# Two sets of scales in a two-layer recurrence on Trainium2: the first 32 steps scaled from their own input

## The chip, the cores and the metric

The kernel runs on all 8 cores of one Trainium2 chip. Each core works on its own 16 rows of the batch and there is no exchange between them. The metric is the device time of the slowest core, in microseconds (us); lower is better.

A core has five engines with a queue each: TensorE (PE; its weight loads are shown as PEld), VectorE (DVE), ScalarE (ACT), GpSimd (POOL) and SyncE (SP). Each works through its own list of instructions strictly in order; a wait on a semaphore holds all that stands behind it on that engine.

## What is computed

x is 128 x 128 x 512 (batch, steps, features), all in float32. Two recurrences run over the 128 steps, the second over the result of the first:

```python
# layer 0, per step t, from h = cond
gate = sigmoid(h @ Wh.T + x[t] @ Wz.T + b0)
h    = tanh(h * (1 - alpha) + gate * x[t]);   x1[t] = x[t] + h
# layer 1, per step t, from g = cond
g    = tanh(x1[t] @ Wx + b1 + g @ Wh1);       out[t] = x1[t] + g
```

## The kernel before

**Numbers.** The four 512 x 512 weights and all that they are multiplied with are split into two float16 parts, hi and lo; three products (hi*hi, hi*lo, lo*hi) are summed in PSUM. So that float16 holds them, every tensor is first multiplied by a power of two. A layer has one set of scales: `C_X` for its input, `C_REC` for its recurrent weights, `SCALE` for the bias, `UNSCALE` for the sum. They are found on the chip from the largest |x| over all steps and from the largest row norm of each weight (sums of squares on ScalarE, a turn of the column to a row on TensorE, a maximum and some exponent arithmetic on VectorE, a spread back to 128 partitions by TensorE).

**Groups.** `FIRST` holds layer 0's input and recurrent weights and the start state; `IN1` and `REC1` hold layer 1's two weights. A group gives an early scale for its tensors (`find_caps`, `find_early`, `take_early`).

**The start.** SyncE issues the loads in this order: layer 0's two weights (1 MB each, in halves), layer 1's input weights, x (4 MB in nine pieces), layer 1's recurrent weights. ScalarE issues the start state, alpha and six rows of bias. ScalarE squares the weights, rounds layer 0's input weights, scales up and rounds layer 1's (`grow_w`, L398), and after the scales rounds layer 0's recurrent weights (`round_w`). VectorE takes the peak of each piece of x (`find_x_peak_part`, L543), then `find_x_cap` (L549), `find_scales` (L564) and `take_scales` (L582), and cuts the low parts of the weights (`cut_w`, L586). GpSimd splits the bias into three bfloat16 rows (`split_bias`, L736) and cuts the low part of layer 1's input weights (`cut_grown`, L752). TensorE turns and spreads small tiles and runs filler products (`keep_warm`, L235) between them.

**The slots.** `slots()` (L179) lists 136 slots. Slot t holds step t of layer 0 and step t - 8 of layer 1; slots 0 to 7 have layer 0 alone, the last eight layer 1 alone. In each slot TensorE does the recurrent products of layer 0 (`first_product`), a part of the input products of the next chunk (`input_products`; chunks of 8 steps in layer 0, of 4 in layer 1) and the recurrent products of layer 1. VectorE sums the parts out of PSUM (`sum_parts`, L627 and L630), combines gate and leak (`gate_input`, L640), cuts the low part of the new state (`cut_h`, L648) and of a piece of two steps' input (`cut_piece`, L655). ScalarE does sigmoid, tanh and the rounding to the high part (L463, L469, L474, L484, L488, L412). GpSimd does the leak, the pairing of x and the two residual sums. Layer 1's recurrent weights are prepared inside slots 0 to 6: sum of squares in `TURN1` = 0, scales in `SPREAD1` = 1 and `TAKE1` = 2, rounding and cutting from `ROUND1` = 3 on, a quarter a slot. In VectorE's list this work stands at the end of a slot, behind `cut_h` of layer 0 and ahead of `cut_piece`.

Of the kernel before, what the change touches and what calls it, by code (L numbers as in the profile page):

```python
# [13 lines left out]
P = 128  # L14
CORES = 8
DMA_INC = 16
WARM = 8
# [22 lines left out]
TURN1, SPREAD1, TAKE1, ROUND1 = 0, 1, 2, 3  # L40


GROUPS = FIRST, IN1, REC1 = range(3)
GROUP_SIZE = (3, 1, 1)

W_IN, W_REC, COND = range(3)
C_X, C_REC, UNSCALE, SCALE = range(4)
BIAS_ROWS = (0, 32, 64)


def cond_recurrences(nc, x, cond, wz, wh0, wx, wh1, b0, alpha, b1, out):
# [5 lines left out]
    X_ENDS = [*range(0, T, 16), T - 8, T]  # L57
# [13 lines left out]
    with ExitStack() as ctx:  # L71
# [9 lines left out]
        def per_layer(make, name, *args):  # L81
# [12 lines left out]

        ident = sb("ident", [P, P])
        ones_row = sb("ones_row", [1, P])
        ones_wide = sb("ones_wide", [P, P])

        squares = sb("squares", [P, K * K * P // W_PARTS], BF16)
        square_parts, square_sum, top, field, caps, early_exp, early_bits, early = (  # L100
            [sb(f"{name}{n}", [rows, GROUP_SIZE[n], *more], dt) for n in GROUPS]
            for name, rows, more, dt in (("square_parts", P, (W_PARTS,), F32), ("square_sum", P, (), F32), ("top", 1, (), F32),
                                         ("field", 1, (), I32), ("caps", 1, (), F32), ("early_exp", 1, (), I32),
                                         ("early_bits", 1, (), I32), ("early", P, (), F32)))
        x_peak_parts = sb("x_peak_parts", [P, len(X_ENDS) - 1])
        x_peak = sb("x_peak", [P, 1])
        x_top = sb("x_top", [1, 2])
        x_field = sb("x_field", [1, 2], I32)
        x_cap = sb("x_cap", [1, 2])
        set_signs = sb("set_signs", [1, 4])  # L110
        set_offset = per_layer(sb, "set_offset", [1, 4])
        sums = per_layer(sb, "sums", [1, 3])
        set_exp = per_layer(sb, "set_exp", [1, 4], I32)
        set_bits = per_layer(sb, "set_bits", [1, 4], I32)
        scales = per_layer(sb, "scales", [P, 4])
        inverse, from_first = sb("inverse", [P, 1]), sb("from_first", [P, 1])

        b_rows = per_layer(sb, "b_rows", [P, K * P])
        b_part = per_layer(sb, "b_part", [P, K * P], BF16)
        b_rest = per_layer(sb, "b_rest", [P, K * P])  # L120
        b_stat = per_layer(sb, "b_stat", [P, K * P], BF16)
        scale_row = per_layer(sb, "scale_row", [P, P], BF16)
# [13 lines left out]
        acc0 = [[bank(f"acc0_{half}{par}")[:, :].rearrange("p (n g t b) -> p n g t b", n=2, g=2, b=B)  # L136
                 for par in range(2)] for half in range(2)]
# [15 lines left out]
        cond_loaded, alpha_loaded, b_zeroed, b_loaded = (sem(n) for n in ("cond_loaded", "alpha_loaded", "b_zeroed", "b_loaded"))  # L153
        x_loaded = [sem(f"x_loaded{n}") for n in range(len(X_ENDS) - 1)]
        w_loaded = [[[sem(f"w_loaded{la}{which}{n}") for n in range(W_PARTS)] for which in range(2)] for la in range(2)]
        b_step, scale_row_made = per_layer(sem, "b_step"), per_layer(sem, "scale_row_made")
        square_part_made, square_made, squares_turned, cap_step, early_step, early_sent, early_made = (
            [sem(f"{name}{n}") for n in GROUPS] for name in (
                "square_part_made", "square_made", "squares_turned", "cap_step", "early_step", "early_sent", "early_made"))
        w_grown = sem("w_grown")  # L160
# [3 lines left out]
            sem(n) for n in ("x_peak_part_made", "x_peak_made", "x_turned", "x_step"))  # L164
        w_hi_made, w_lo_made = ([[sem(f"{n}{la}{which}") for which in range(2)] for la in range(2)]
# [68 lines left out]
        def _(pe):  # L234
# [610 lines left out]
```

## Time and profile before

| | us |
|---|---|
| median of 3 runs (lowest, highest) | 373.4 (373.2, 373.58) |
| the profiled execution: its time | 375.98 |
| its span on the slowest core, core 7 (other cores 367.9 to 373.6) | 374.0 |
| core 7, busy: PE / DVE / ACT / POOL | 323.5 / 255.5 / 248.2 / 134.4 |

All rows below are of core 7 in that one execution; times are us from the start of its span. In a row of the timeline stand the start, the length, the engine, the line of the kernel, the operation, the output tile, `<-`, the input tiles, the shapes and a count (neighbouring equal instructions are merged); in brackets the idle time of the engine just before and what ended it. In a row of the stretches stand the stretch, its length, the busy time and number of instructions of each engine, the clock granted to TensorE as a share of 2.4 GHz, the busy share of the DMA engines and GB/s. In a row of the groups stand line, engine, operation, tiles, shapes and count, then the busy time in us and the mean ns of one, then idle time before.

### The profile page before, as it was taken

How to read it: one execution, taken by the hardware profiler on the slowest of the kernel's cores; microseconds unless marked ns; L12 is line 12 of the kernel's file. 1: busy time of each engine (PE TensorE's matmuls, PEld its weight loads, DVE VectorE, ACT ScalarE, POOL GpSimd, SP SyncE). 2: the span in 40 equal slices, each digit the busy share in tenths (PEclk: the TensorE clock that was granted, in tenths of full speed). 3: DMA queues.
4: the chain of work that ended last, by engine and by line, in shares of the span. 5: the costliest groups of instructions: out<-in, count | busy, mean ns of one | idle time of the engine just before them, and what ended most of it. 6: DMA issues, size and time to landing. Idle time of an engine off the chain costs nothing.

```text
span 373.6 us, 23120 instructions; the slowest of 8 cores (367.9 to 374.0 us)
## 1 busy us (share of the span) xinstructions
PE 323.5 (87%) x9947; PEld 310.5 (83%) x9947; DVE 255.7 (68%) x1231; ACT 248.2 (66%) x1178; POOL 134.4 (36%) x350
## 2 busy tenths in 40 slices
PE   0105657899999999999999999999999999999873
PEld 0002545799999999999999999999999999999873
DVE  0297657777777777777777777777777777666521
ACT  4652525577777777777777777777777777776621
POOL 3532027333333333333333333333333333333210
PEclk9999665699999999999999999999999999996665
DMA  7993000000000000000000000000000000000000
GB/s 155 294 329 126 1 2 3 4 5 31 6 31 8 27 10 27 9 25 14 25 12 24 15 21 18 12 23 11 28 10 29 9 29 6 33 4 31 5 32 28
DMA packets 5298, 14.10 MB, mean 38 GB/s; under 512 B 838, under 2 KB 1094, under 8 KB 5196
## 3 DMA queue, kind: packets, MB, share of 16 engines
q1 hardware_dynamic: 4896, 12.59, 10.8%
q8 instruction: 77, 1.26, 1.4%
q14 instruction: 25, 0.20, 0.2%
q10 hardware_dynamic: 300, 0.05, 0.1%
HBM read 8.44 MB, written 4.19 MB: 34 GB/s over the span
## 4 chain that ended last, share of the span: by engine, by line
PE 80%; DVE 9%; DMA 4%; ACT 3%; issue 2%; SPq 1%; ACTq 0%; POOLq 0%; POOL 0%; DVEq 0%
PE acc L301 27%; PE acc L291 26%; PE acc L274 16%; PE acc L276 8%; DMA x_in<-x 4%; PE acc L271 3%; DVE x_peak_parts L545 2%; ACT h L469 1%; DVE z L627 1%; PE gate L237 1%; DVE arg L640 1%; SPq L218 1%; DVE h_parts L648 1%; DVE w_lo_rec L588 1%; DVE w_lo_in L588 1%
## 5 line engine op out<-in xcount | busy, mean ns | idle before, releaser
L291 PE MATMUL acc<-h_parts,w_lo_rec 128*128 128x16 f16 x4096 | 160.2, 170 | 10.0 <-ACT h_parts L474 5.3
L301 PE MATMUL acc<-h_parts,w_hi_rec 128*128 128x32 f16 x4096 | 155.9, 178 | 0.3
L627 DVE TENSOR_REDUCE z<-acc 128x64 f32<-128x128 f32 (+1 forms) x381 | 93.3, 246 | 83.3 <-PE acc L301 62.4
L291 PEld LDWEIGHTS acc<-h_parts,w_lo_rec 128*128 128x128 f16 x4096 | 136.0, 97 | 14.4 <-ACT h_parts L474 7.3
L301 PEld LDWEIGHTS acc<-h_parts,w_hi_rec 128*128 128x128 f16 x4096 | 130.2, 97 | 0.8 <-DVE h_parts L648 0.2
L274 PE MATMUL acc<-x_parts,w_hi_in 128*128 128x128 f16 (+1 forms) x768 | 124.0, 248 | 0.0
L276 PE MATMUL acc<-x_parts,w_lo_in 128*128 128x64 f16 (+1 forms) x768 | 113.6, 210 | 0.0
L758 POOL TENSOR_TENSOR x_leaked<-h,leak 128x64 f32<-128x64 f32 x127 | 43.5, 343 | 180.6 <-DVE h_parts L648 180.5
L274 PEld LDWEIGHTS acc<-x_parts,w_hi_in 128*128 128x128 f16 x768 | 73.6, 102 | 3.0
L276 PEld LDWEIGHTS acc<-x_parts,w_lo_in 128*128 128x128 f16 x768 | 73.5, 102 | 0.0
L463 ACT ACTIVATE gate<-z 128x32 f32<-128x32 f32 x256 | 51.0, 201 | 33.5 <-DVE z L627 14.4
L648 DVE SCALAR_TENSOR_TENSOR h_parts<-h,h_parts 128x64 f16<-128x64 f32 (+1 forms) x381 | 64.1, 195 | 7.7 <-ACT h_parts L488 4.4
L469 ACT ACTIVATE h<-arg 128x32 f32<-128x32 f32 x256 | 51.6, 231 | 25.2 <-DVE arg L640 24.4
L640 DVE TENSOR_TENSOR_SCAN arg<-gate,x_leaked 128x64 f32<-128x64 f32 x256 | 63.2, 287 | 1.8 <-ACT gate L463 1.4
L484 ACT ACTIVATE h<-z 128x64 f32<-128x64 f32 x128 | 32.8, 257 | 36.4 <-DVE z L627 35.4
L474 ACT ACTIVATE h_parts<-h 128x32 f16<-128x32 f32 x254 | 45.1, 222 | 0.0
L271 PE MATMUL acc<-scale_row,b_stat 128*128 128x64 bf16 (+1 forms) x192 | 39.0, 203 | 5.3 <-DVE x_parts L598 3.1
L805 POOL TENSOR_TENSOR outs<-x,h 128x128 f32<-128x128 f32 x64 | 29.2, 456 | 37.3 <-DVE h_parts L648 34.4
L488 ACT ACTIVATE h_parts<-h 128x64 f16<-128x64 f32 x127 | 32.6, 257 | 4.0
L792 POOL TENSOR_TENSOR x<-x_in,h 128x128 f32<-128x128 f32 x64 | 28.9, 452 | 1.8 <-ACT h L469 1.8
L271 PEld LDWEIGHTS acc<-scale_row,b_stat 128*128 128x128 bf16 x192 | 18.8, 98 | 6.2 <-issue 5.2
L655 DVE SCALAR_TENSOR_TENSOR x_parts<-x,scales,x_parts 128x128 f16<-128x128 f32 x64 | 22.6, 352 | 0.0
(89 smaller groups left out, 164.7 us busy)
## 6 DMA issues: line engine op xcount, KB each, us to landing
out<-outs SPq DMA_DIRECT2D x15, 256.0 KB, 2.2
x_in<-x SPq DMA_DIRECT2D x7, 512.0 KB, 15.7
w_rec<-wh SPq DMA_DIRECT2D x4, 512.0 KB, 15.2
w_in<-wz SPq DMA_DIRECT2D x2, 512.0 KB, 6.1
w_in<-wx SPq DMA_DIRECT2D x2, 512.0 KB, 12.2
x_in<-x SPq DMA_DIRECT2D x2, 256.0 KB, 19.5
out<-outs SPq DMA_DIRECT2D x1, 192.0 KB, 1.9
b_rows<-b ACTq DMA_DIRECT2D x6, 2.0 KB
```

Source lines behind the costliest of these rows:

```text
L271: nc.tensor.matmul(acc[:, 0], b_stat[layer][:, cols], scale_row[layer][:, :CHUNK[layer] * B], start=first, stop=False, skip_group_check=True)
L274: nc.tensor.matmul(acc, w_hi[layer][W_IN][:, k, cols], x_parts[:, :, :, k, :], start=False, stop=False, skip_group_check=True)
L276: mm = nc.tensor.matmul(acc[:, 0], w_lo[layer][W_IN][:, k, cols], x_parts[:, 0, :, k, :], start=False, stop=False, skip_group_check=True)
L291: mm = nc.tensor.matmul(acc[:, 0, at, :], w_lo[layer][W_REC][:, k, g * P:(g + 1) * P], h_parts[layer][:, k, 0, :], start=first and step == ...
L301: mm = nc.tensor.matmul(acc[:, :, at, :], w_hi[layer][W_REC][:, k, g * P:(g + 1) * P], h_parts[layer][:, k, :, :], start=False, stop=k == ...
L463: nc.scalar.activation(gate[n][:, :, :, 1], z[0][:, of(ks), :], ACT.Sigmoid, scale=unscale[0]).then_inc(gate_made, 1)
L469: nc.scalar.activation(h[0][:, t % 4, of(ks), :], arg0[:, of(ks), :, 1], ACT.Tanh).then_inc(h_made[0], 1)
L474: nc.scalar.activation(h_parts[0][:, of(ks), 0, :], h[0][:, t % 4, of(ks), :], ACT.Copy, scale=STATE).then_inc(hi_made[0], 1)
L627: nc.vector.tensor_reduce(z[layer][:, of(ks), :], acc(chunk), AXIS.X, ALU.add).then_inc(z_made[layer], 1)
L640: nc.vector.tensor_tensor_scan(arg0[:, ks].rearrange("p k b two -> p (k b two)"), gate[n].rearrange("p k b two -> p (k b two)"), x_leaked[ ...
L648: nc.vector.scalar_tensor_tensor(h_parts[layer][:, of(ks), 1, :], h[layer][:, step % 4, of(ks), :], STATE, h_parts[layer][:, of(ks), 0, :] ...
L758: nc.gpsimd.tensor_tensor(x_leaked[:, step % 4, :, :, 1], state, leak[:, :].unsqueeze(2).broadcast_to([P, K, B]), ALU.mult).then_inc(leake ...
```

## The change

- **Two sets of scales.** Steps 0 to 31 (`EPOCH` = 32) use scales made from the peak of their own x, later steps a second set made from the peak of all x. The peaks of x are taken in pieces of 8 steps: four before the loop, the other twelve in slots 0 to 9 (`PEAKS`). The second set is found in slots 9 to 11 (`EPOCH_TURN` = 10). In slots 12 to 15 (layer 0) and 16 to 19 (layer 1) VectorE multiplies the four halves of the hi and lo recurrent weights by the ratio of the two scales into `w_later`, which steps from 32 on use.
- **The bias as columns.** Two DMAs load the biases as columns of 128 x 4; VectorE splits them (`split_bias`), TensorE turns them into rows (`turn_bias`), ScalarE copies them to `b_stat`. This stands first on each of these engines. GpSimd splits no bias any more.
- **Layer 1's weights in the first slots.** Both of layer 1's weights are loaded behind the first 32 steps of x. Its input weights are scaled, rounded and cut in slots 0 to 4 (rounding on ScalarE straight from the loaded weights, cutting on VectorE in quarters; GpSimd has no part in it), its recurrent weights in slots 0 to 7.
- The recurrent weights of layer 0 have a group of their own, `REC0`, whose cap is found behind `FIRST`'s early scales. The filler products are 2 + 4 + 3 + 3 instead of 8 + 2 + 3. The second chunk's cut (`cut_first(1)`) is done ahead of slot 0.

The core of the diff ("..." marks what is left out):

```diff
-TURN1, SPREAD1, TAKE1, ROUND1 = 0, 1, 2, 3
+EPOCH, EPOCH_TURN = 32, 10
+SQUARES_REC1, TURN_IN1, TURN_REC1, ROUND_IN1, ROUND_REC1 = 0, 0, 2, 2, 5
+PEAKS = (2, 2, 1, 1, 1, 1, 1, 1, 1, 1)
+RESCALE = (12, 16)
...
 # SyncE
             load_w(0, W_REC, wh0)
-            load_w(1, W_IN, wx)
             for n, (begin, end) in enumerate(zip(X_ENDS, X_ENDS[1:])):
+                if begin == EPOCH:
+                    load_w(1, W_IN, wx)
+                    load_w(1, W_REC, wh1)
                 sp.dma_start(x_in[:, begin:end], x[:, begin:end]).then_inc(x_loaded[n], DMA_INC)
-            load_w(1, W_REC, wh1)
...
 # TensorE, start
+            for layer in range(2):
+                turn_bias(layer)
+            pe.wait_ge(b_made, 2)
+            turn_squares(FIRST)
+            spread_early(FIRST)
             keep_warm(2)
+            turn_squares(REC0)
+            keep_warm(4)
+            turn_x_peak(0)
             keep_warm(3)
+            spread_set(0, 0)
+            keep_warm(3)
...
 # TensorE, at the end of a slot
+                if at == TURN_IN1:
+                    turn_squares(IN1)
+                if at == TURN_IN1 + 1:
+                    spread_early(IN1)
+                if at == TURN_REC1:
                     turn_squares(REC1)
+                if at == TURN_REC1 + 1:
+                    spread_set(1, 0)
+                if at == EPOCH_TURN - 1:
+                    turn_x_peak(1)
+                if at == EPOCH_TURN:
+                    for layer in range(2):
+                        spread_set(layer, 1)
+                if at == EPOCH_TURN + 1:
+                    for layer in range(2):
+                        pe.wait_ge(scales_made[layer], 2)
...
 # ScalarE, start
+            for layer, src in enumerate((b0, b1)):
+                act.dma_start(b_in[:, layer * K:(layer + 1) * K], src).then_inc(b_loaded, DMA_INC)
+            for layer in range(2):
+                act.wait_ge(b_turned, layer + 1)
+                nc.scalar.activation(b_stat[layer][:, :], b_turned_rows[layer], ACT.Copy).then_inc(b_made, 1)
+            for n in range(SQUARE_PARTS[FIRST]):
+                sum_weight_squares(FIRST, 0, W_IN, n)
             act.wait_ge(cond_loaded, DMA_INC)
+            for n in range(SQUARE_PARTS[FIRST]):
+                sum_squares(FIRST, COND, n, h_init[:, of(HALVES[n])])
+            sum_weight_squares(REC0, 0, W_REC, 0)
             act.wait_ge(early_made[FIRST], 1)
+            round_w(0, W_IN, 0, early[FIRST][:, W_IN:W_IN + 1], W_PARTS)
+            sum_weight_squares(REC0, 0, W_REC, 1)
+            round_w(0, W_IN, 1, early[FIRST][:, W_IN:W_IN + 1], W_PARTS)
+            sum_weight_squares(IN1, 1, W_IN, 0)
+            load_scales(0, 0)
...
 # ScalarE, in a slot, ahead of layer 1's tanh
+                if SQUARES_REC1 <= at < SQUARES_REC1 + 2:
+                    for n in range(2):
+                        sum_weight_squares(REC1, 1, W_REC, 2 * (at - SQUARES_REC1) + n)
+                if ROUND_IN1 <= at < ROUND_IN1 + 2:
+                    for n in range(2):
+                        round_w(1, W_IN, 2 * (at - ROUND_IN1) + n, early[IN1][:, 0:1], W_PIECES)
...
+                if at == EPOCH_TURN + 1:
+                    for layer in range(2):
+                        load_scales(layer, 1)
...
 # VectorE
+            def rescale_w(layer, n):
+                dve.wait_ge(ratio_step[layer], 2)
...
+                nc.vector.tensor_scalar(w_part(w_later[layer][n // 2], n % 2), w_part((w_hi, w_lo)[n // 2][layer][W_REC], n % 2),
+                                        ratio[layer][:, :], None, ALU.mult).then_inc(w_later_made[layer], 1)
+            def split_bias():
+                dve.wait_ge(b_loaded, 2 * DMA_INC)
+                for n in range(BIAS_PARTS):
+                    left = b_rest[:, n - 1] if n else b_in[:, :]
+                    nc.vector.tensor_copy(b_part[:, n], left).then_inc(b_step, 1)
...
+            split_bias()
             sum_parts_of_squares(FIRST)
             find_caps(FIRST)
             find_early(FIRST)
             add_input_cap(0)
...
+            first_state(0)
+            sum_parts_of_squares(REC0)
+            cut_w(0, W_IN, 0, early[FIRST][:, W_IN:W_IN + 1], W_PARTS)
+            find_caps(REC0)
+            add_state_cap(0)
+            for n in range(EPOCH // PEAK):
+                find_x_peak_part(n)
+                if n == 1:
+                    cut_w(0, W_IN, 1, early[FIRST][:, W_IN:W_IN + 1], W_PARTS)
+            find_x_peak(0)
+            find_x_cap(0)
+            find_scales(0, 0)
...
 # VectorE, at the end of a slot, between cut_h(0, t) and cut_piece
+                if at == TURN_IN1 + 1:
+                    find_caps(IN1)
+                    find_early(IN1)
+                    add_input_cap(1)
...
+                if at == TURN_REC1 + 1:
                     find_caps(REC1)
                     add_state_cap(1)
+                    find_scales(1, 0)
...
+                if ROUND_IN1 < at <= ROUND_IN1 + 2:
+                    for n in range(2):
+                        cut_w(1, W_IN, 2 * (at - ROUND_IN1 - 1) + n, early[IN1][:, 0:1], W_PIECES)
+                if ROUND_REC1 < at <= ROUND_REC1 + 2:
+                    for n in range(2):
+                        cut_w(1, W_REC, 2 * (at - ROUND_REC1 - 1) + n, scales[1][0][:, C_REC:C_REC + 1], W_PIECES)
+                if at == ROUND_REC1 + 2:
+                    first_state(1)
+                for n in peaks_of(at):
+                    find_x_peak_part(n)
+                if at == EPOCH_TURN - 1:
+                    find_x_peak(1)
+                if at == EPOCH_TURN:
+                    find_x_cap(1)
+                    for layer in range(2):
+                        find_scales(layer, 1)
+                if at == EPOCH_TURN + 1:
+                    for layer in range(2):
+                        take_scales(layer, 1)
+                    for layer in range(2):
+                        find_ratio(layer)
+                        fill_scale_row(layer, 1)
+                for layer in range(2):
+                    if 0 <= at - RESCALE[layer] < 4:
+                        rescale_w(layer, at - RESCALE[layer])
+                for piece in pieces_of(at):
                     cut_piece(*piece)
...
 # GpSimd
-            for n in range(len(BIAS_ROWS)):
-                split_bias(0, n)
-            for n in range(W_PARTS):
-                cut_grown(1, W_IN, n)
...
-                    if 1 <= t <= len(BIAS_ROWS):
-                        split_bias(1, t - 1)
```

## Rows read from the trace of the kernel before

**Rows 1.** Stretches: the steady part, all engines (PE, PEld, DVE, ACT, POOL)

```profile
74.50:335.00 260.50, 260.47 (x8634) 257.48 (x8630) 195.25 (x998) 196.61 (x996) 98.81 (x279) 1.00 0.05 18
```

**Rows 2.** Timeline, VectorE, slots 0, 1, 7 and the first sum of slot 8

```profile
44.01 0.36 DVE L630 TENSOR_REDUCE z_first<-acc 128x32 f32<-128x64 f32 x2 [2.91 <-PE acc L301]
...
46.43 0.75 DVE L598 SCALAR_TENSOR_TENSOR x_parts<-x_in,scales,x_parts 128x512 f16<-128x512 f32 x1
...
51.42 0.27 DVE L502 TENSOR_REDUCE top<-acc 1x1 f32<-1x128 f32 x1
...
53.55 0.16 DVE L579 TENSOR_SCALAR set_bits<-set_exp 1x4 int32<-1x4 int32 x1
...
68.95 0.34 DVE L627 TENSOR_REDUCE z<-acc 128x32 f32<-128x64 f32 x2
...
70.67 0.75 DVE L588 SCALAR_TENSOR_TENSOR w_lo_rec<-w_rec,scales,w_hi_rec 128x512 f16<-128x512 f32 x1
71.33 0.38 DVE L655 SCALAR_TENSOR_TENSOR x_parts<-x,scales,x_parts 128x128 f16<-128x128 f32 x1
71.64 0.34 DVE L627 TENSOR_REDUCE z<-acc 128x32 f32<-128x64 f32 x2
```

**Rows 3.** Timeline, VectorE, the start

```profile
13.66 0.16 DVE L495 TENSOR_REDUCE square_sum<-square_parts 128x3 f32<-128x6 f32 x1 [12.39 <-ACT squares L387]
...
17.28 0.16 DVE L541 COPY early<-gate 128x3 f32<-128x3 f32 x1 [0.47 <-PE gate L248]
...
32.30 0.16 DVE L552 TENSOR_REDUCE x_peak<-x_peak_parts 128x1 f32<-128x9 f32 x1
33.73 0.28 DVE L554 TENSOR_REDUCE x_top<-gate 1x1 f32<-1x128 f32 x1 [1.27 <-PE gate L253]
...
35.91 0.16 DVE L584 COPY scales<-gate 128x4 f32<-128x4 f32 x1 [0.41 <-PE gate L257]
```

**Rows 4.** Timeline, ScalarE and its queue (ACTq), the start

```profile
1.25 0.37 ACTq L426 DMA_DIRECT2D alpha_in<-alpha  x1
...
12.48 1.06 ACT L387 ACTIVATE squares<-w_rec 128x1024 bf16<-128x1024 f32 x1
...
36.95 2.56 ACT L376 ACTIVATE w_hi_rec<-w_rec,scales 128x512 f16<-128x512 f32 x4 [4.80 <-DVE scales L584]
```

**Rows 5.** DMA issues: count, KB each, us from issue to landing

```profile
alpha_in<-alpha ACTq DMA_DIRECT2D x1, 2.0 KB, 7.2
```

**Rows 6.** Timeline, GpSimd: the first bias row, and the leak twice

```profile
12.46 0.61 POOL L747 CAST b_part<-b_rows 65x512 bf16<-65x512 f32 x1 [9.07 <-DMA b_rows<-b]
...
63.60 0.29 POOL L758 TENSOR_TENSOR x_leaked<-h,leak 128x64 f32<-128x64 f32 x1
...
65.46 0.73 POOL L758 TENSOR_TENSOR x_leaked<-h,leak 128x64 f32<-128x64 f32 x1 [1.33 <-DVE h_parts L648]
```

**Rows 7.** Timeline, TensorE, three columns turned to rows

```profile
13.97 0.80 PE L243 MATMUL gate<-ident,square_sum 128*1 128x128 f32 x3 [13.97 <-DVE square_sum L495]
```

**Rows 8.** Groups by line and form, VectorE, the whole span

```profile
L588 DVE SCALAR_TENSOR_TENSOR w_lo_in<-w_in,early,w_hi_in 128x1024 f16<-128x1024 f32 x2 | 2.5, 1263 | 0.0
...
L545 DVE TENSOR_REDUCE x_peak_parts<-x_in 128x1 f32<-128x512 f32 x2 | 1.3, 663 | 0.0
...
L593 DVE TENSOR_SCALAR x_parts<-x_in,scales 128x512 f16<-128x512 f32 x1 | 0.5, 485 | 0.0
```

**Rows 9.** Timeline, VectorE, one slot of the steady part

```profile
130.77 0.52 DVE L627 TENSOR_REDUCE z<-acc 128x32 f32<-128x64 f32 x2
...
132.47 0.28 DVE L648 SCALAR_TENSOR_TENSOR h_parts<-h,h_parts 128x32 f16<-128x32 f32 x2
...
133.11 0.53 DVE L627 TENSOR_REDUCE z<-acc 128x32 f32<-128x64 f32 x2
```

**Rows 10.** Stretches, TensorE alone, around the scales of layer 1

```profile
52.00:54.00 2.00, 0.24 (x2) 0.98 0.00 0
54.00:56.00 2.00, 1.21 (x34) 0.50 0.00 0
```

More of the change, by code:

```diff
@@ L100, in cond_recurrences @@
+        squares = sb("squares", [P, K * K * P // 2], BF16)
         square_parts, square_sum, top, field, caps, early_exp, early_bits, early = (
             [sb(f"{name}{n}", [rows, GROUP_SIZE[n], *more], dt) for n in GROUPS]
-            for name, rows, more, dt in (("square_parts", P, (W_PARTS,), F32), ("square_sum", P, (), F32), ("top", 1, (), F32),
+            for name, rows, more, dt in (("square_parts", P, (4,), F32), ("square_sum", P, (), F32), ("top", 1, (), F32),
                                          ("field", 1, (), I32), ("caps", 1, (), F32), ("early_exp", 1, (), I32),
@@ L120, in cond_recurrences @@
-        b_rest = per_layer(sb, "b_rest", [P, K * P])
-        b_stat = per_layer(sb, "b_stat", [P, K * P], BF16)
-        scale_row = per_layer(sb, "scale_row", [P, P], BF16)
+        cap_sums = per_layer(sb, "cap_sums", [1, 2])
+        sums, set_exp, set_bits, scales, scale_row = (
+            [[sb(f"{name}{la}{e}", shape, dt) for e in range(2)] for la in range(2)] for name, shape, dt in (
+                ("sums", [1, 2], F32), ("set_exp", [1, 4], I32), ("set_bits", [1, 4], I32), ("scales", [P, 4], F32),
+                ("scale_row", [BIAS_PARTS, P], BF16)))
@@ L210, in nth_piece, with epoch_of, squares_before, peaks_of @@
             return n + 1 - (0 if layer else 2 * CHUNK[0] // PIECE)
+        def epoch_of(step):
+            return int(step >= EPOCH)
+        def squares_before(group):
+            return sum(GROUP_SIZE[n] * SQUARE_PARTS[n] for n in range(group))
+        def peaks_of(at):
+            first = EPOCH // PEAK + sum(PEAKS[:at])
+            return range(first, first + PEAKS[at]) if at < len(PEAKS) else ()
         block = ctx.enter_context(nc.Block())
@@ L357, in _ @@
                 if t is not None:
+                    if t == EPOCH:
+                        pe.wait_ge(w_later_made[0], 4)
                     first_product(t)
@@ L573, in find_scales @@
+                nc.vector.tensor_tensor(sums[layer][epoch][:, 1:2], sums[layer][epoch][:, 0:1], cap_sums[layer][:, 0:1],
                                         ALU.min).then_inc(step, 1)
-                dve.wait_ge(step, 2)
+                dve.wait_ge(step, done + 2)
                 dve.wait_ge(signs_set, 2)
-                nc.vector.scalar_tensor_tensor(set_exp[layer][:, :], set_signs[:, :], sums[layer][:, 1:2],
+                nc.vector.scalar_tensor_tensor(set_exp[layer][epoch][:, :], set_signs[:, :], sums[layer][epoch][:, 1:2],
@@ L655, in cut_piece @@
                 nc.vector.scalar_tensor_tensor(parts[layer][:, chunk % 2, 1, at], (x1 if layer else x_in)[:, steps],
-                                               scales[layer][:, C_X:C_X + 1], parts[layer][:, chunk % 2, 0, at],
+                                               scales[layer][epoch_of(steps.start)][:, C_X:C_X + 1],
+                                               parts[layer][:, chunk % 2, 0, at],
                                                ALU.mult, ALU.subtract).then_inc(x_lo_made[layer], 1)
```

363 lines of the change are left out of this document (162 added, 201 removed).

## The prediction

> **What bounds the kernel now.** I read the cores first, then the busy time by stage, then the order of time on each engine at the start, the first eight slots, and last a slot of the steady part. All rows are of core 7, the slowest (374.0 us). From 74.5 to 335 us TensorE is busy 260.47 of 260.5 us [rows 1]; its instructions are not changed in number or shape, so nothing is to be won there, only lost where another engine makes it wait. What can move is the part before: the start up to the first sum of step 0 at 44.01, and slots 0 to 7, from there to 71.64, 27.63 us [rows 2]. At the start VectorE reads all of x for its peak; that ends at 32.30, the scales are out at 35.91 + 0.16 = 36.07 [rows 3]. In slots 0 to 7 only layer 0 runs, and from slot 2 on VectorE sets the pace: in slot 7 the sum starts at 68.95, the added work at 70.67, and the next sum follows that work without a gap at 71.64 [rows 2]. So a slot lasts 1.72 us (a chain that alternates between VectorE and ScalarE) plus whatever VectorE is given behind it.
>
> **The start.** It no longer waits for all of x, but gets a longer chain ahead. The two bias loads stand directly behind alpha's on ScalarE's queue; alpha, issued at 1.25, takes 7.2 us to land [rows 4, 5], so I put the second bias at 9.2. Bounds: alpha's own 8.45, and the 12.46 at which GpSimd had its bias rows [rows 6]. VectorE's first work is now the split, six dependent operations of 0.2 (33.73 to 35.91 holds eight such and TensorE's spread) [rows 3]: 10.4. TensorE turns four columns where three took 0.80 [rows 7], 1.1 and some 0.2 of handing over: 11.7; the second layer's four are done at 12.7. ScalarE copies two rows of 512 at 0.64 each (four pieces in 2.56) [rows 4]: 13.3. Only now come the squares: a weight half starts at 12.48 and its sum at 13.66, so 1.2 each [rows 3, 4]; two of them, and 0.7 for the start state (estimate, between nothing and two weight halves): 16.4, against 13.66 before. From there to the early scales took 13.66 to 17.44 [rows 3]; one column less to turn and to reduce saves 0.4: 19.8. Then ScalarE rounds the first half (1.2, between the 1.06 of a square and two quarters of 0.64) and squares the second recurrent half (1.2) [rows 4]: 22.2, and VectorE, which waits for that, does in order the cut of a half (1.26 [rows 8], 1.2 in a row, since operations overlap by some 0.07: 70.67 + 0.75 against 71.33 [rows 2]), the recurrent cap (0.8), two peaks of 8 steps (0.66 each [rows 8], 0.6 in a row), a cut and two peaks: 27.8. The way from the peak to the scales took 32.30 to 36.07, but 0.8 of it (estimate) was TensorE still warming: the top of x came only at 33.73 [rows 3]; 3.0 without: scales at 30.9, **5.2 us earlier**. It is ScalarE and VectorE that set this, not x: the first 32 steps are 1 MB behind 2 MB of weights, where before 3 MB of weights stood ahead of x. By the bounds of the bias load alone the gain is 2 to 6.
>
> **Slots 0 to 7.** What VectorE is given, each in a row: peak 0.6, cut of a quarter 0.66 (70.67 to 71.33), cut of a piece 0.31 (71.33 to 71.64) [rows 2]. The eight small operations of the layer's cap and scales take 51.42 to 53.71, 2.29 [rows 2]; layer 1's input weights need five such, 1.1 (1.0 to 1.4).
> - Slot 0: the first has two more sums, 2.42 to its added work (44.01 to 46.43 [rows 2]); sum, two peaks, a piece: 1.6. 4.0.
> - Slot 1: caps and exponent 1.1, offsets 0.25, two peaks: 4.3.
> - Slot 2: TensorE turns a column ahead of the next step, 0.3 + 0.3 + a step's products of 1.0 (estimate), which outlasts VectorE's 1.2: 3.4.
> - Slot 3: 2.29, two quarters of the input weights (on GpSimd before the loop until now), a peak: 5.9.
> - Slot 4: scales and scale row 0.45, two quarters, peak, piece: 4.4. Slot 5: peak, two pieces: 2.95.
> - Slot 6: two quarters, peak, piece: 3.95. Slot 7: the same and the first state, 0.6: 4.5.
>
> Sum 33.4 against 27.63: **5.8 us later** (4.2 to 8, by the small chains and the overlap). ScalarE's added squares and roundings, two of some 0.65 in a slot, start behind its own step and end before the next sum, so I cost them at nothing; were VectorE's work gone, they would show. What is taken away is in the 27.63: the wait of layer 0's input products for the second chunk and GpSimd's split of layer 1's bias.
>
> **Slots 8 to 19.** Here the slot is 2.34 (130.77 to 133.11), and from the end of layer 0's cut (132.75) to the next sum are 0.36, which a piece's cut of 0.31 to 0.35 fills [rows 9]. So about 0.3 more per slot is free, the rest counts (slack 0.1 to 0.4, estimate).
> - Slot 8: a peak, 0.5 (0.3 to 0.6).
> - Slot 9: TensorE must turn the peak column before step 10: 0.6 + 0.15 on VectorE, 0.4, then the products, where they now overlap: 1.6.
> - Slot 10: four operations for x's cap and eight for the scales of both layers, 12 at 0.2 to 0.29 [rows 2, 3]: 2.4 to 3.4, taken as 2.7, and TensorE stands behind with its two spreads, then the whole of step 11: 3.7 (3.0 to 4.4).
> - Slot 11: ScalarE loads four registers ahead of layer 1's tanh; two took 36.07 to 36.95 [rows 3, 4], so 1.8, and tanh, rounding and a piece follow before layer 0's next gate: 2.1 (1.4, VectorE's share, to 2.6).
> - The clock: with TensorE busy 0.24 us of 52 to 54 the granted clock was still 0.98, and then 0.50 (1.2 of 2.4 GHz) from 54 [rows 10]. The hole of slot 10 is as long, so I count two slots at the low clock, 1.5 (0 to 4).
> - Eight rescales of 128x1024, f16: no row shows one. From below a tensor_scalar of half the size, 0.485; from above the 1.26 of the two-input cut of that size [rows 8]. I take 0.5, near the first, as it is the same kind of operation: 0.2 over the slack, 1.6 (0 to 7).
>
> Together **11.0 us later** (5.5 to 16). The Trainium skill (VectorE: DVE Perf Modes, The perf-mode tier table) has tensor_scalar on 16-bit data at twice the rate of 32-bit data; by its figures a rescale would be an estimated 0.35 to 0.42 and the sum about 1 lower. No run here shows it yet.
>
> **Sum.** -5.2 + 5.8 + 11.0 = +11.6: the profiled execution, 375.98 with its 2.0 around the span, goes to 387.6. It is 0.7% above the median of 373.4; on that, **385.0**.
>
> **Rivals.**
> - *The slots hide the work (faster).* At the low clock TensorE's products take longer, and it, not VectorE, could set slots 0 to 11. Then only TensorE's wait in slot 10 stays: -5.2 + 3.7 = -1.5, 371.9. It is faster as soon as slots 0 to 19 lose less than 5.2. Against it: the sums follow VectorE's work without a gap [rows 2]. 0.07.
> - *GpSimd and VectorE exclude each other.* GpSimd's leak takes 0.29 alone and 0.73 where VectorE cuts weights [rows 6]. The rescale stands where GpSimd starts its leak; if VectorE then loses that 0.44 in each of eight slots: +3.5, 388.5. The Trainium skill (SBUF — State Buffer, SBUF: two separate sides) says that the port pair is held exclusively for a whole instruction, by the engine that starts first; by that rule the loser could be either. 0.16.
> - *The start gains what it is meant to.* If the bias lands with or before alpha and ScalarE's chain is off the path, the start is 12 earlier, not 5.2, with x's landing as its limit: 378.2. Against it: alpha's 7.2. 0.12.
> - *The bias lands as late as before*, at 12.46: +3.3, 388.3. 0.10.
>
> My forecast keeps 0.55. The cases from 378.2 to 388.5 hold 0.93; with the bounds of the rescale and the clock I take **378 to 391**, which leaves out the first rival and mishaps above. Faster by over 0.2% (what this measurement can tell): 0.07; within 0.2%: 0.02; slower: 0.91.
>
> **What would show it.** In the profile after: the first square of a weight on ScalarE near 13, not 6 to 8; scales of layer 0 near 31; slot 3 near 6 us and slot 0 to 8 some 33; TensorE idle close to 3 us in slot 10 and the low clock behind it; rescales of 0.4 to 0.6; from slot 20 the 2.34 of before. I am wrong if the scales are out by 25, if sums in slots 3 to 7 start with VectorE idle ahead, or if slots 9 to 12 keep 2.34.

## The result and the profile after

| | us |
|---|---|
| before: median of 4 runs on the same chip | 373.3 (372.91 to 373.58) |
| after: median of 4 runs | 423.48 (423.36 to 423.82) |
| ratio | 1.1347, interval 1.1327 to 1.1366 |
| forecast, with its range | 385.0 (378 to 391) |

The change costs 50 us, where 11.6 were forecast. To see where they lie I cut the span of both traces at the first sum of slots 0, 8 and 20 (the rows of VectorE's sums, as in [rows 2] for before); "forecast" adds the terms of the prediction to before. Each column is the slowest core of its kernel; the kernels of the later columns are the experiments below. A few executions of a kernel are slower as a whole; the ratios leave them out. The ratios of the experiments go by runs of before beside them, with medians of 374.2.

| stage, us | before | forecast | after | 128 bias rows in after | v2 | v4 |
|---|---|---|---|---|---|---|
| start, to the first sum | 44.01 | 38.8 | 45.12 | 42.78 | 34.13 | 36.23 |
| slots 0 to 7 | 27.63 | 33.4 | 32.00 | 31.87 | 31.99 | 28.74 |
| slots 8 to 19 | 28.59 | 39.6 | 39.47 | 36.68 | 36.68 | 29.87 |
| slot 20 to the end | 273.77 | 273.8 | 305.41 | 273.57 | 273.90 | 275.06 |
| span | 374.0 | 385.6 | 422.0 | 384.9 | 376.7 | 369.9 |

31.6 of the 48 us by which the span grew lie behind slot 20, where I had put nothing. The page of after, its first lines and one of its groups (columns as in the groups of before):

```profile
span 422.0 us, 23222 instructions; the slowest of 8 cores (418.0 to 422.0 us)
...
PE 370.3 (88%) x9959; PEld 336.1 (80%) x9959; DVE 263.6 (62%) x1281; ACT 249.0 (59%) x1184; POOL 118.7 (28%) x328
...
L316 PE MATMUL acc<-scale_row,b_stat 3*128 3x64 bf16 (+1 forms) x192 | 40.9, 213 | 3.2 <-DVE x_parts L757 1.8
```

The stretch from 150 to 300 us, after (columns as in [rows 1]):

```profile
150.00:300.00 150.00, 150.00 (x4416) 141.74 (x4415) 100.52 (x514) 102.11 (x513) 50.41 (x142) 1.00 0.06 18
```

TensorE is as busy as in [rows 1], every microsecond of it, but it does 4416 products in 150 us; the same stretch with the one edit of the first experiment has 4967. So a busy TensorE does less in the same time at the same granted clock (1.00). The slots show the rhythm. VectorE's timeline, after, the sums that open slots 29 and 37:

```profile
140.15 0.53 DVE L729 TENSOR_REDUCE z<-acc 128x32 f32<-128x64 f32 x2
...
161.22 0.53 DVE L729 TENSOR_REDUCE z<-acc 128x32 f32<-128x64 f32 x2
```

Eight slots in 21.07 us, 2.63 each (half of them 2.73, half 2.53), against 2.34 in [rows 9]. The reader finds the place by going through one slot of TensorE, product by product. After, products (PE):

```profile
200.73 0.35 PE L350 MATMUL acc<-h_parts,w_in 128*128 128x32 f16 x8
201.01 0.22 PE L316 MATMUL acc<-scale_row,b_stat 3*128 3x128 bf16 x1
201.17 0.28 PE L320 MATMUL acc<-x_parts,w_hi_in 128*128 128x256 f16 x1
201.29 0.22 PE L322 MATMUL acc<-x_parts,w_lo_in 128*128 128x128 f16 x1
```

After, weight loads (PEld) of the same stretch:

```profile
200.71 0.27 PEld L350 LDWEIGHTS acc<-h_parts,w_in 128*128 128x128 f16 x8
201.01 0.09 PEld L316 LDWEIGHTS acc<-scale_row,b_stat 3*128 3x128 bf16 x1
201.17 0.10 PEld L320 LDWEIGHTS acc<-x_parts,w_hi_in 128*128 128x128 f16 x1
```

L316 is the product of the bias. Its shape is `3*128`, three contraction rows, with 128 columns. Its weights are loaded at 201.01, when it starts itself, not under the products in front of it, and the next product, L320, and its weight load both start only at 201.17. The diff says so in three declarations which neither my excerpt nor my prediction has: `b_stat`, in which GpSimd had zeroed all rows but the three of the bias, `scale_row` and `ones_wide` shrink from 128 rows to `BIAS_PARTS` = 3 (the first experiment below undoes them).

The start and slots 9 to 12, after, by VectorE's timeline:

```profile
15.61 0.17 DVE L680 CAST b_part<-b_in 128x8 bf16<-128x8 f32 x1 [14.32 <-DMA b_in<-b]
...
36.58 0.16 DVE L657 COPY scales<-gate 128x4 f32<-128x4 f32 x1 [0.62 <-PE gate L295]
...
45.12 0.36 DVE L732 TENSOR_REDUCE z_first<-acc 128x32 f32<-128x64 f32 x2 [3.16 <-PE acc L350]
...
90.17 0.55 DVE L729 TENSOR_REDUCE z<-acc 128x32 f32<-128x64 f32 x2 [1.07 <-PE acc L350]
...
93.98 0.33 DVE L757 SCALAR_TENSOR_TENSOR x_parts<-x,scales,x_parts 128x128 f16<-128x128 f32 x1
94.25 0.34 DVE L729 TENSOR_REDUCE z<-acc 128x32 f32<-128x64 f32 x2
...
96.27 0.48 DVE L672 TENSOR_SCALAR w_in<-w_hi_rec,ratio 128x1024 f16<-128x1024 f16 x1
96.66 0.38 DVE L757 SCALAR_TENSOR_TENSOR x_parts<-x_in,scales,x_parts 128x128 f16<-128x128 f32 x1
```

ScalarE's timeline and the DMA issues of the start, after:

```profile
18.00 0.59 ACT L495 ACTIVATE b_stat<-gate 3x512 bf16<-3x512 f32 x1 [15.32 <-PE gate L301]
...
19.35 1.04 ACT L458 ACTIVATE squares<-w_in 128x1024 bf16<-128x1024 f32 x1
```

```profile
b_in<-b ACTq DMA_DIRECT2D x2, 2.0 KB, 11.7
alpha_in<-alpha ACTq DMA_DIRECT2D x1, 2.0 KB, 8.2
```

The bias lands at 15.6, 11.7 us behind its issue (the middle of the two loads), and all of the start hangs on it: the first square at 19.35, the scales at 36.58, the first sum at 45.12. On the eight cores the split starts between 12.64 and 15.61, and on each of them the scales' row stands 20.96 or 20.97 behind it. The sum of slot 11 waits 1.07 us for TensorE (90.17), whose products stood behind the spreads of slot 10.

### The profile page after: what moved, and what is told of

It reads as the page before. It is cut to its first block, busy times and chain, and to the rows that moved or that the text cites. A ratio compares the mean times of both kernels' runs of the same rounds, so it can differ in the third digit from the quotient of the medians.

```text
span 422.0 us, 23222 instructions; the slowest of 8 cores (418.0 to 422.0 us)
## 1 busy us (share of the span) xinstructions
PE 370.3 (88%) x9959; PEld 336.1 (80%) x9959; DVE 263.6 (62%) x1281; ACT 249.0 (59%) x1184; POOL 118.7 (28%) x328
## 4 chain that ended last, share of the span: by engine, by line
PE 79%; DVE 10%; ACT 4%; DMA 3%; issue 2%; ACTq 0%; POOLq 0%; POOL 0%; DVEq 0%
PE acc L350 24%; PE acc L340 22%; PE acc L320 18%; PE acc L322 7%; PE acc L316 6%; DMA b_in<-b 3%; DVE x_peak_parts L614 2%; ACT h L526 1%; DVE w_lo_in L689 1%; DVE z L729 1%; ACT squares L458 1%; DVE arg L742 1%; DVE h_parts L750 1%; DVE w_lo_rec L689 1%; DVE x_parts L757 1%
## 5 line engine op out<-in xcount | busy, mean ns | idle before, releaser
L320 PE MATMUL acc<-x_parts,w_hi_in 128*128 128x128 f16 (+1 forms) x768 | 128.9, 254 | 0.0
L340 PE MATMUL acc<-h_parts,w_in 128*128 128x16 f16 x3072 | 120.0, 170 | 4.8 <-ACT h_parts L557 3.9
L350 PE MATMUL acc<-h_parts,w_in 128*128 128x32 f16 x3072 | 116.9, 178 | 0.2
L322 PE MATMUL acc<-x_parts,w_lo_in 128*128 128x64 f16 (+1 forms) x768 | 117.1, 213 | 0.0
L340 PEld LDWEIGHTS acc<-h_parts,w_in 128*128 128x128 f16 x3072 | 101.9, 97 | 7.0 <-ACT h_parts L557 4.8
L350 PEld LDWEIGHTS acc<-h_parts,w_in 128*128 128x128 f16 x3072 | 97.6, 97 | 0.5 <-DVE h_parts L750 0.2
L320 PEld LDWEIGHTS acc<-x_parts,w_hi_in 128*128 128x128 f16 x768 | 73.6, 103 | 13.5
L322 PEld LDWEIGHTS acc<-x_parts,w_lo_in 128*128 128x128 f16 x768 | 74.8, 103 | 0.0
L340 PE MATMUL acc<-h_parts,w_lo_rec 128*128 128x16 f16 x1024 | 40.8, 171 | 3.5 <-ACT h_parts L531 3.2
L316 PE MATMUL acc<-scale_row,b_stat 3*128 3x64 bf16 (+1 forms) x192 | 40.9, 213 | 3.2 <-DVE x_parts L757 1.8
L340 PEld LDWEIGHTS acc<-h_parts,w_lo_rec 128*128 128x128 f16 x1024 | 35.0, 99 | 6.0 <-ACT h_parts L531 4.6
L350 PE MATMUL acc<-h_parts,w_hi_rec 128*128 128x32 f16 x1024 | 39.4, 180 | 0.0
```

The lines of the kernel that those rows point to most:

```text
L316: nc.tensor.matmul(acc[:, 0], b_stat[layer][:, cols], scale_row[layer][epoch_of(c * CHUNK[layer])][:, :CHUNK[layer] * B], start=first, sto ...
L320: nc.tensor.matmul(acc, w_hi[layer][W_IN][:, k, cols], x_parts[:, :, :, k, :], start=False, stop=False, skip_group_check=True)
L322: mm = nc.tensor.matmul(acc[:, 0], w_lo[layer][W_IN][:, k, cols], x_parts[:, 0, :, k, :], start=False, stop=False, skip_group_check=True)
L340: mm = nc.tensor.matmul(acc[:, 0, at, :], w_rec(layer, step, 1)[:, k, g * P:(g + 1) * P], h_parts[layer][:, k, 0, :], start=first and step ...
L350: mm = nc.tensor.matmul(acc[:, :, at, :], w_rec(layer, step, 0)[:, k, g * P:(g + 1) * P], h_parts[layer][:, k, :, :], start=False, stop=k ...
```

## Experiments

Theory, from the rows above: a product with few contraction rows between products with 128 costs TensorE some 0.2 us, because it neither takes its weights in beside the work ahead nor lets the next product do so. Against it: the slots are longer because VectorE or GpSimd got more work, or because of the second set of scales.

**128 bias rows in the changed kernel** (after_rows128).

```diff
-        ones_wide = sb("ones_wide", [BIAS_PARTS, P])
+        ones_wide = sb("ones_wide", [P, P])
-                ("scale_row", [BIAS_PARTS, P], BF16)))
+                ("scale_row", [P, P], BF16)))
-        b_stat = per_layer(sb, "b_stat", [BIAS_PARTS, K * P], BF16)
+        b_stat = per_layer(sb, "b_stat", [P, K * P], BF16)
...
+                act.wait_ge(b_zeroed, 2)
-                nc.scalar.activation(b_stat[layer][:, :], b_turned_rows[layer], ACT.Copy).then_inc(b_made, 1)
+                nc.scalar.activation(b_stat[layer][0:BIAS_PARTS, :], b_turned_rows[layer], ACT.Copy).then_inc(b_made, 1)
...
-                                        scales[layer][epoch][0:BIAS_PARTS, SCALE:SCALE + 1], None,
+                                        scales[layer][epoch][:, SCALE:SCALE + 1], None,
...
+                nc.gpsimd.memset(b_stat[layer][:, :], 0.0).then_inc(b_zeroed, 1)
```

> The changed kernel with one part undone: the bias products contract over 128 rows again (the three bias rows stand in a tile whose other rows are zero), as in the kernel before, instead of over 3. Theory R (the 3-row product holds TensorE up, about 0.2 us each, 192 of them): the steady slot goes from 2.63 back to 2.34 us and the time from 423.5 to about 389 (0.29 x 112 slots, and a little in slots 8 to 19). Rival W (the weights of the later steps, read from the place of the loaded ones, or the new waits make the slots longer): the slot stays at 2.63 and the time at 423.

385.89 us (two runs, 384.96 and 386.81), ratio to before 1.0299 (1.0173 to 1.0425). The page of this kernel, TensorE's line, and its stretches, the steady part and slots 10, 11, 12, 13 to 14 and 15 to 19:

```profile
PE 329.5 (86%) x9959; PEld 312.3 (81%) x9959; DVE 263.6 (68%) x1281; ACT 247.1 (64%) x1184; POOL 118.4 (31%) x330
```

```profile
150.00:300.00 150.00, 150.00 (x4967) 148.14 (x4964) 112.97 (x577) 114.07 (x578) 57.00 (x160) 1.00 0.06 19
81.21:87.26 6.05, 4.37 (x93) 4.05 (x90) 3.71 (x21) 1.76 (x9) 0.99 (x3) 0.50 0.01 3
87.26:91.13 3.87, 3.79 (x97) 3.55 (x94) 2.94 (x17) 1.24 (x7) 0.71 (x2) 0.50 0.02 4
91.13:93.81 2.68, 2.68 (x74) 2.14 (x73) 2.22 (x11) 2.12 (x12) 1.00 (x3) 0.82 0.00 0
93.81:98.93 5.12, 4.92 (x162) 4.68 (x158) 4.15 (x22) 3.38 (x18) 2.17 (x6) 1.00 0.02 5
98.93:111.33 12.40, 12.21 (x395) 11.61 (x392) 10.57 (x52) 8.44 (x45) 5.12 (x13) 1.00 0.08 26
```

Between 150 and 300 us TensorE is again busy all the time, with 4967 products; slot 20 to the end is 273.57 against 273.77 before. Everything else of the change is left in, so none of the loss behind slot 20 is due to it. The start of this kernel, VectorE's timeline, the landing of the bias, the scales and the first sum:

```profile
14.86 0.17 DVE L681 CAST b_part<-b_in 128x8 bf16<-128x8 f32 x1 [13.59 <-DMA b_in<-b]
...
35.81 0.16 DVE L658 COPY scales<-gate 128x4 f32<-128x4 f32 x1 [0.62 <-PE gate L295]
...
42.78 0.36 DVE L733 TENSOR_REDUCE z_first<-acc 128x32 f32<-128x64 f32 x2 [1.59 <-PE acc L350]
```

**3 bias rows in the kernel before** (before_rows3; the bias parts in rows 32 and 64 are left out of the product).

```diff
-                    nc.tensor.matmul(acc[:, 0], b_stat[layer][:, cols], scale_row[layer][:, :CHUNK[layer] * B],
+                    nc.tensor.matmul(acc[:, 0], b_stat[layer][0:3, cols], scale_row[layer][0:3, :CHUNK[layer] * B],
```

> The kernel before with one part of the change alone: the bias products contract over the first 3 rows only (two of the three bias parts, which stand in rows 32 and 64, are left out of the sum). Theory R: every slot that TensorE sets is 0.29 longer, so 373.3 becomes about 406. Rival W: no change, 373.

411.97 us, ratio 1.0995 (1.0876 to 1.1115), some 6 above the 406 expected: 37.8 us for 192 products, 0.197 each (0.17 to 0.22 by the interval). The slots are 2.73 and 2.53 here too. Layer 1 has one such product in each slot and layer 0 one in half of them, 1.5 on average, and (2.634 - 2.34) / 1.5 is 0.196: two ways to the same price. A slot with two of them is 0.39 longer, one with one 0.19.

**The bias product twice in a row** (after_bias_twice; the bias is added twice).

```diff
+                    for again in range(2):
-                    nc.tensor.matmul(acc[:, 0], b_stat[layer][:, cols],
+                        nc.tensor.matmul(acc[:, 0], b_stat[layer][:, cols],
...
-                                     start=first, stop=False, skip_group_check=True)
+                                         start=first and not again, stop=False, skip_group_check=True)
```

> The changed kernel with each bias product done twice in a row (so the bias is added twice). Theory S (the cost of a 3-row product is that of changing from 128 rows to 3 and back, once per group): the second costs only its own columns, 0.03 to 0.06 us, 192 of them: 423.5 becomes 430 to 436. Theory M (each 3-row product is slow by itself): another 0.2 us each, about 460.

431.16 us in the profiled execution, 7.7 above after. Eight slots last 21.54 us (sums at 155.02 and 176.56) against 21.07, so each of the twelve added products costs 0.04. TensorE's products in this kernel:

```profile
201.99 0.55 PE L351 MATMUL acc<-h_parts,w_in 128*128 128x32 f16 x16
202.47 0.23 PE L317 MATMUL acc<-scale_row,b_stat 3*128 3x64 bf16 x2
202.63 0.23 PE L321 MATMUL acc<-x_parts,w_hi_in 128*128 128x128 f16 x1
```

The pair of 64 columns each stands 0.16 ahead of L321, where a single one of 64 columns stands 0.13 ahead of L320 in after (199.65 and 199.78). The price is for the way into and out of the small shape, not for the small product itself.

**64 and 65 bias rows in the kernel before** (before_rows64 leaves out the third bias part, which lies in row 64; before_rows65 has `0:65` in the same places and leaves out nothing).

```diff
-                    nc.tensor.matmul(acc[:, 0], b_stat[layer][:, cols], scale_row[layer][:, :CHUNK[layer] * B],
+                    nc.tensor.matmul(acc[:, 0], b_stat[layer][0:64, cols], scale_row[layer][0:64, :CHUNK[layer] * B],
```

> The kernel before, with the bias product contracting over rows 0 to 63 of its 128-row operands (the third part of the bias, which lies in row 64, is left out). Theory A, the array is put into another layout when a product has at most 64 contraction rows, and each change back and forth empties it: as with 3 rows, steady slots of 2.73 and 2.53 instead of 2.34, about 410 us. Theory B, only very few rows cost (32 or fewer): 2.34, about 374. Theory C, what costs is any product that leaves rows of the array unused: as A here.

> The kernel before, with the bias product contracting over rows 0 to 64, which holds all three parts of the bias. Theory A (the layout changes at 64 rows and below): no cost, slots of 2.34, about 374 us. Theory B (32 or fewer rows): about 374 too. Theory C (any row count below 128): slots of 2.73 and 2.53, about 410.

64 rows: 414.62 us, ratio 1.1082 (1.1022 to 1.1142). 65 rows: 375.42, ratio 1.0034 (1.0008 to 1.0061), with slots of 2.34 as before; what its 1.2 us over before are is open. TensorE's products with 64 rows:

```profile
201.16 0.35 PE L301 MATMUL acc<-h_parts,w_hi_rec 128*128 128x32 f16 x8
201.44 0.23 PE L271 MATMUL acc<-scale_row,b_stat 64*128 64x128 bf16 x1
201.60 0.28 PE L274 MATMUL acc<-x_parts,w_hi_in 128*128 128x256 f16 x1
```

The same with 65 rows:

```profile
196.59 0.35 PE L301 MATMUL acc<-h_parts,w_hi_rec 128*128 128x32 f16 x8
196.79 0.22 PE L271 MATMUL acc<-scale_row,b_stat 65*128 65x128 bf16 x1
196.84 0.27 PE L274 MATMUL acc<-x_parts,w_hi_in 128*128 128x256 f16 x1
```

And its weight loads (PEld), which start 0.03 and 0.05 ahead of their products, the second with the product in front of it, where after has them start with their own:

```profile
196.76 0.10 PEld L271 LDWEIGHTS acc<-scale_row,b_stat 65*128 65x128 bf16 x1
196.79 0.10 PEld L274 LDWEIGHTS acc<-x_parts,w_hi_in 128*128 128x128 f16 x1
```

From the start of the eight products L301 to the bias product are 0.28 against 0.20, from there to L274 0.16 against 0.05: 0.19 in all, the price above. One row more takes it away, so what counts is not the amount of work, nor that rows stay unused (theory C), nor that the rows are very few (theory B): the step lies between 64 and 65 contraction rows. The Trainium skill (TensorEngine Tiling (Array Packing), Tiling Modes) has row layouts of 128, 64 and 32 rows for the array, and says that changing between them empties the engine ("Mode switching requires drain"). That would fit, but the profile names no layout and no run here shows one: the boundary and the price are measured, the change of layout as their cause is argued.

**The bias loads first** (after_bias_first).

```diff
+            for layer, src in enumerate((b0, b1)):
+                act.dma_start(b_in[:, layer * K:(layer + 1) * K], src).then_inc(b_loaded, DMA_INC)
...
-            for layer, src in enumerate((b0, b1)):
-                act.dma_start(b_in[:, layer * K:(layer + 1) * K], src).then_inc(b_loaded, DMA_INC)
```

> The changed kernel with the two bias loads issued first on ScalarE's queue, ahead of the start state and alpha. Theory Q (they land late because of what stands ahead of them on the queue and in the engines): the split on VectorE starts at 5 to 7 instead of 15.6, the scales come some 9 us earlier and the time is about 414.5. Rival (a load of 128 rows of 16 bytes lands late wherever it stands, as it shares the engines with the 1 MB loads): under 3 us earlier, 421 or more.

418.61 us, 4.9 less than after. VectorE's timeline of this kernel, and its DMA issues:

```profile
11.16 0.17 DVE L680 CAST b_part<-b_in 128x8 bf16<-128x8 f32 x1 [9.88 <-DMA b_in<-b]
...
32.13 0.16 DVE L657 COPY scales<-gate 128x4 f32<-128x4 f32 x1 [0.62 <-PE gate L295]
...
40.25 0.36 DVE L732 TENSOR_REDUCE z_first<-acc 128x32 f32<-128x64 f32 x2 [2.74 <-PE acc L350]
```

```profile
b_in<-b ACTq DMA_DIRECT2D x2, 2.0 KB, 8.0
h_init<-cond ACTq DMA_DIRECT2D x1, 32.0 KB, 12.2
alpha_in<-alpha ACTq DMA_DIRECT2D x1, 2.0 KB, 12.8
```

The bias lands 4.45 earlier, the scales come 4.45 earlier and the first sum 4.87: the start is one chain from the bias on. Neither expectation came: the gain is half of the 9 us of theory Q and more than the 3 of its rival. Each of the three loads takes longer the later it is issued, 8.0 to 12.8, and alpha, pushed behind, went from 8.2 to 12.8; whether the place in the queue or the time of issue does it, these runs do not separate.

**v2**: 128 bias rows, the bias loads first, ScalarE's first squares ahead of the bias copies, VectorE's peaks of x ahead of its cuts, TensorE waiting for the bias rows only ahead of the first input products. The part on ScalarE's order:

```diff
...
-            for layer in range(2):
-                act.wait_ge(b_turned, layer + 1)
-                nc.scalar.activation(b_stat[layer][:, :], b_turned_rows[layer], ACT.Copy).then_inc(b_made, 1)
...
-            sum_weight_squares(REC0, 0, W_REC, 0)
+            for n in range(2):
+                sum_weight_squares(REC0, 0, W_REC, n)
+            for layer in range(2):
+                act.wait_ge(b_turned, layer + 1)
+                act.wait_ge(b_zeroed, 2)
+                nc.scalar.activation(b_stat[layer][0:BIAS_PARTS, :], b_turned_rows[layer], ACT.Copy).then_inc(b_made, 1)
...
```

> The changed kernel with 128 bias rows again, the bias loads first on ScalarE's queue, ScalarE's first squares ahead of the two bias copies, VectorE's x peaks ahead of its cuts, and the bias products waiting only where the first sum needs them. With the bias landing at 11.2 as in the run where its loads stood first, the splitting and turning no longer lies in front of ScalarE's squares (which can begin with the first weights near 7 to 12.5): early scales at some 23 to 27 instead of 36.7, and with slots 0 to 19 as they are in the changed kernel (+15 over before) 372 to 378 us. Rival, by which the start is bound by the landing of x and of the weights and not by ScalarE's order: scales at 31 or later, 381 to 384.

377.37 us, ratio 1.0079 (1.0046 to 1.0111), as expected. VectorE's timeline, the scales and the first sum:

```profile
26.66 0.16 DVE L658 COPY scales<-gate 128x4 f32<-128x4 f32 x1 [0.62 <-PE gate L295]
...
34.13 0.35 DVE L733 TENSOR_REDUCE z_first<-acc 128x32 f32<-128x64 f32 x2 [2.08 <-PE acc L350]
```

The scales come 9.9 earlier than in after and the first sum 8.65 earlier than with 128 rows alone; slots 0 to 19 cost what they cost there (31.99 and 36.68). Against before the start gains 9.9 and the slots lose 4.4 + 8.1 + 0.1 = 12.6: 2.7 slower in the span.

**v4**: v2 with the second set from step 64 on, and its work cut up: peaks of 4 steps in slots 8 to 23, one small chain a slot from 24 on, rescales in quarters in slots 40 to 55.

```diff
-EPOCH, EPOCH_TURN = 32, 10
+EPOCH = 64
+HALF_PEAKS, PEAK_AT, TURN_AT, CAP_AT, SPREAD_AT = 8, 24, 25, 26, 33
...
-RESCALE = (12, 16)
+RESCALE = (40, 48)
...
```

> The former with the change of scales at step 64 instead of 32, and its work cut into small pieces over slots 8 to 56 (peaks of 4 steps, one of the small chains per slot, rescales in quarters). If the +11 of slots 8 to 19 came from too much given to VectorE and TensorE in single slots, and a slot has about 0.3 us to spare, nearly all of it goes: 362 to 368 us, below the kernel before. Rival, by which a slot has nothing to spare and each small operation costs its own time wherever it stands (12 small operations, 14 peaks of 0.4, 16 rescales of 0.3: some 12 us): 372 to 378, no better than the former kernel.

372.59 us, ratio 0.996 (0.9934 to 0.9986): the one version faster than before, by 0.4%, and not the 1.4 to 3% that I expected. VectorE's timeline, the scales and the first sum:

```profile
29.58 0.16 DVE L667 COPY scales<-gate 128x4 f32<-128x4 f32 x1 [0.62 <-PE gate L291]
...
36.23 0.36 DVE L742 TENSOR_REDUCE z_first<-acc 128x32 f32<-128x64 f32 x2 [1.27 <-PE acc L346]
```

Two sizes were wrong. Four more peaks ahead of the loop bring the scales at 29.58, not 26.66, so the start gains 7.8, where v2 gained 9.9. And the slots lose 1.1 + 1.3 + 1.3 = 3.7 us over before, where I expected nearly all of the loss to go. The time is within the rival's figures, but its mechanism is not what happened: v2 loses 12.6 in the slots with the work whole, v4 3.7 with it cut up. Of those 8.9, 2.1 came back in the start, where the four peaks went (first sum at 36.23, not 34.13).

## Why the prediction was wrong

**The step that failed** is the first: "its instructions are not changed in number or shape, so nothing is to be won there, only lost where another engine makes it wait." The number of products is hardly changed (9947 before, 9959 after), but the shape of 192 of them is, and the sum has no term for it. It is 31.6 us behind slot 20 and, by the table, 2.8 in slots 8 to 19 (39.47 - 36.68) and 0.1 in slots 0 to 7; in the start the first sum stands 8.54 behind the scales' row (45.12 - 36.58) where it stands 6.97 behind it with 128 rows (42.78 - 35.81), another 1.6 (on the mean of the eight cores 8.1 against 6.9, 1.2). That is 36 of the 48. Of the 2.8, 0.8 lie in slot 13 alone, 3.23 against 2.42, more than its one bias product costs: the low clock lasted longer too. Slot 12 of after is still at 0.50 and slots 13 to 14 have 0.86, where the kernel with 128 rows has 0.82 and 1.00. Slot 12 and slots 13 to 14, after:

```profile
94.25:97.03 2.78, 2.78 (x68) 2.45 (x68) 2.20 (x11) 2.14 (x12) 1.05 (x3) 0.50 0.00 0
97.03:103.05 6.02, 5.80 (x164) 5.30 (x161) 4.17 (x21) 3.51 (x18) 2.10 (x6) 0.86 0.02 4
```

Of the signs that I had named, it is the last that speaks of this step, "from slot 20 the 2.34 of before": it was 2.63. I looked at which engine waits and not at what TensorE is given, although I had found that it has no idle time at all: on such an engine 0.3 us per slot go straight to the end.

**The rest of the sum held**, as the kernel with 128 bias rows shows: 385.89 against 385.0, +10.9 in the span against +11.6. It held as a whole better than in its parts:
- *Start*, -5.2 forecast, -1.2 measured. The failed term is the landing of the bias: put at 9.2, with 12.46 as the far bound, and measured at 15.61 in after and 14.9 here (on the other cores 12.6 to 14.2 and 11.8 to 13.7). My bounds were rows of other loads: alpha's stands one place ahead in the queue, and the six rows of 12.46, at the place of the new loads, are not spread over 128 partitions. From the landing to the end of the scales I had 21.7, and 36.74 - 15.61 is 21.1, so that chain was right. The scales come 0.1 earlier than before; the other 1.1 stand behind them, where before has 8.1 from the scales' row to the first sum (44.01 - 35.91) and this kernel 6.97, but the eight cores of before have 5.8 to 8.1 there, so that is no gain of the change. The rival "the bias lands as late as before" had the right kind and too small a size.
- *Slots 0 to 7*, 33.4 forecast, 31.87 measured; slot by slot 3.9, 4.0, 2.9, 5.2, 4.4, 2.9, 3.95 and 4.6 against 4.0, 4.3, 3.4, 5.9, 4.4, 2.95, 3.95 and 4.5. Counting VectorE's work in a row was the right model, and "the slots hide the work" fell. The excess is in slots 1 and 3, where I added small operations at their full length (the eight of slot 3 took 1.5, not 2.29), and in slot 2, where VectorE's 1.72 + 1.2 set the length and not TensorE's turn of a column.
- *Slots 8 to 19*, +11.0 forecast, +8.1 measured. Slot 9 gave 1.5 (1.6 forecast), slot 10 3.7 (3.7), slot 11 1.5 (2.1), slot 8 -0.1 (0.5; I had counted from 2.34, but this slot has 2.87 before). Slots 12 to 19 gave 1.5 for what I had as two terms, rescale 1.6 and clock 1.5. The clock was wrong in kind: it had not fallen in slot 10 but stood at 0.50, 1.2 GHz, there already (81.21 to 87.26 above) and, with TensorE busy 3.79 of 3.87 us in slot 11, was back in slot 12 (0.82, then 1.00), so there was no new fall to pay for. Of the 1.5, 1.15 lie in slots 13 to 19, all at 1.00 (the two stretches behind slot 12 above), so they go with the rescales and not with the clock; slot 12 has 0.35 with a rescale of its own, so the clock's share behind slot 11 is 0.35 at most. The low clock is inside slots 9 to 11 instead, where before has 1.00 [rows 1]: TensorE's idle time in slot 10 was 1.7 us (6.05 - 4.37), not close to 3, as its products took longer there. How much of the 6.7 of these slots it is, no run isolates, so that slots 9 and 10 came out as forecast is in part luck. And slot 11 was not ScalarE's: slot 12's sum follows VectorE's last cut without a wait (93.98 and 94.25 above), and the 1.5 is near the 1.4 that I had as VectorE's share.
- *The rescale*, 0.5 forecast: its row in after has 0.48, and the next operation starts 0.39 behind it (96.27 to 96.66). The Trainium skill's figures (VectorE: DVE Perf Modes, The perf-mode tier table) had given an estimated 0.35 to 0.42; the trace agrees with that from start to start, not in the row's length.
- *GpSimd and VectorE exclude each other*: beside a rescale it is GpSimd that loses. GpSimd's timeline with 128 bias rows, the leak during the rescale at 93.11:

```profile
93.27 0.48 POOL L867 TENSOR_TENSOR x_leaked<-h,leak 128x64 f32<-128x64 f32 x1 [0.84 <-DVE h_parts L751]
```

  0.48 against a mean of 0.34 for the 127 leaks. All eight rescales have a leak beside them, so no row shows one alone, but they take 0.48 to 0.49 where the rival needed 0.94. That rival fell.
- *"The start gains what it is meant to"*, 12 us, needed more than an early bias: with the loads first alone the start gained 4.9, with ScalarE's and VectorE's order changed as well (v2) the first sum came 9.9 earlier than before the change.

That the misses cancel (the late bias +4, the slots -4.5) is luck.

## What to carry to other kernels

Go through the diff for shapes, not only for counts and waits: every operand whose partition count changes is a changed product, and on an engine that is never idle its price times its count goes to the end in full. A busy share of 100% doesn't say how much is done; compare the number of instructions in the same stretch. A few-row product (a bias, a rank-one term) among products with 128 rows is better padded with zero rows, here to 65 or more, than cut to what it needs (385.9 against 423.5 us). Work for a later stage is better added in pieces that fit the slack of a slot, though not all of it hides: v4 still loses 3.7 us in its slots.

## What the runs showed of the hardware

- A bias product with 3 or 64 contraction rows between products with 128 costs 0.2 us more than one with 65 or 128, at a granted clock of 1.00; a second one directly behind it 0.04. The time is counted as busy: TensorE's busy time in after is 370.3 us, with 128 rows 329.5, for the same 9959 products.
- Small loads of 2 KB to 128 partitions, issued at the start beside megabytes of weights, took 8.0 to 12.8 us to land in after and after_bias_first, the longer the further back in ScalarE's queue they stood ([rows 5] had 7.2 for alpha).
